# Two layers of attention and experts: one block, maxima as rows of the stacked queries, inverses of softmax sums on 8 columns

### What is the reference?

```python
q = apply_rope((xn @ wq + bq).reshape(B, S, 16, 16))
k = apply_rope((xn @ wk + bk).reshape(B, S, 16, 16))
v = (xn @ wv + bv).reshape(B, S, 16, 16)
scores = einsum('bshd,bthd->bhst', q, k) / sqrt(16)
scores = where(causal, scores, -inf)
probs = softmax(scores, axis=-1)
out = einsum('bhst,bthd->bshd', probs, v).reshape(B, S, 256)
return out @ wo + bo + residual
```

### What does the change do?

The two blocks become one: POOL clears the semaphores of layer 0's attention while layer 0's experts run, and each engine waits for that once instead of meeting at a barrier. The ring roundings of four of layer 1's chunks go ahead of the attention, the rest are placed otherwise in it. The three parts of the maxima are copied into spare rows of the stacked queries (half by ACT, half by DVE), against ones in the same rows of the stacked keys, so that the matmul of keys by queries adds them and L1407 goes. For three of the four stages the sums are taken as 8 columns, inverted there, and spread over the rows by 8 small matmuls; the last stage keeps its way. The residual sum and the low parts of three stages' outputs go from DVE to POOL. `o_raw` and `o_t` have two buffers. The host's constants follow.

```diff
@@ experts(): scalar stream
-            if c + look in rounded:
-                stream.high(act, first_chunk + c + look)
+            if c in rounded:
+                stream.high(act, first_chunk + rounded[c])
@@ rotary_attention()
+    row_sums = misc[:, P:P + NS * HPT]
+    spread_inv = misc[:, TQ:2 * TQ]
+    max_rows = lambda t, hh: q_stack[t % 3][32 * hh:32 * hh + TOPS, hh, :]
+    max_turned = lambda hh: misc.bitcast(bf16)[32 * hh:32 * hh + TOPS, 0:TQ]
...
     def gpsimd(pool):
...
+        pool.wait_ge(s["rot_lo"], 2)
         pool.wait_ge(s["xhat"], 1)
         pool.tensor_tensor(xhat[:, :, :], xhat[:, :, :], x[:, :, :], ALU.add).then_inc(s["xsum"], 1)
+        def low(t):
+            pool.wait_ge(s["o_hi"], t + 1)
+            pool.tensor_tensor(o_lo[:, t, :], o_t[t % 2][:, :], o_hi[:, t, :].bitcast(f32), ALU.subtract).then_inc(s["o_lo"], 1)
+        residual()
+        stream.low(pool, CH0 + NEXT, 3)
+        stream.low(pool, CH0 + NEXT + 1, 3)
+        low(0)
+        stream.low(pool, CH0 + NEXT + 2, 3)
+        low(1)
+        low(2)
+        stream.low(pool, CH0 + NEXT + 3, 3)
@@ scalar stream
+        for c in range(CH0 + NEXT, CH0 + RING - 2):
+            stream.high(act, c)
...
-            act.activation(k_stack[t % 3][:, :], stacks, ACT.Copy).then_inc(s["ks"], 1)
+            act.activation(k_stack[t % 3][:, :], stacks, ACT.Identity, bias=rope[:, R_ONES:R_ONES + 1]).then_inc(s["ks"], 1)
...
-            act.activation(mT[t % 2][:, :], misc.bitcast(bf16)[:, 0:TQ], ACT.Copy).then_inc(s["mT"], 1)
+            for hh in range(HPT // 2):
+                act.activation(max_rows(t, hh), max_turned(hh), ACT.Copy).then_inc(s["mT"], 1)
...
-                if u in (0, 5 if t < LAST else 2):
-                    stream.high(act, CH0 + 2 * t + (u > 0))
+                if (t, u) in ((2, 5), (3, 2)):
+                    stream.high(act, CH0 + RING + t - 4)
@@ vector stream
-        def scaled(part):
-            t, at = PARTS[part]
-            dve.wait_ge(s["sum_psum"], part + 1)
-            dve.reciprocal(rinv[:, at], sums_at(part)).then_inc(s["recip"], 1)
...
+        def maxima_turned(t):
+            dve.wait_ge(s["mT_psum"], t + 1)
+            for hh in range(HPT // 2, HPT):
+                dve.tensor_copy(max_rows(t, hh), max_turned(hh)).then_inc(s["mT_dve"], 1)
+        def inverse(t):
+            dve.wait_ge(s["sum_psum"], t + 1)
+            dve.reciprocal(row_inv[:, :, :].rearrange("p s h -> p (s h)"), row_sums).then_inc(s["recip"], 1)
+        def scaled(t):
+            dve.wait_ge(s["inv_psum"], t + 1)
+            if t >= 2:
+                dve.wait_ge(s["o_lo"], t - 1)
+            dve.tensor_tensor(o_t[t % 2][:, :], o_raw[t % 2][:, :], spread_inv, ALU.mult).then_inc(s["o_t"], 1)
...
-                    else:
-                        residual()
@@ tensor stream, keys(t, u)
-            for e, h in enumerate(hh):
-                pe.matmul(out[:, e, :], conb[:, M_ONE + h * P:M_ONE + (h + 1) * P], mT[t % 2][:, q0:], start=False, stop=False, skip_group_check=True)
...
+        def sums(t):
+            pe.wait_ge(s["o_raw"], t + 1)
+            if t >= 1:
+                pe.wait_ge(s["o_t"], t)
+            for i in range(NS):
+                last = pe.matmul(row_sums[:, i * HPT:(i + 1) * HPT], o_raw[t % 2][:, i * P:(i + 1) * P], rope[:, R_ROW:R_ROW + HPT],
+                                 start=True, stop=True, skip_group_check=True)
+            last.then_inc(s["sum_psum"], 1)
+        def inverses_spread(t):
+            pe.wait_ge(s["recip"], t + 1)
+            for i in range(NS):
+                for h in range(HPT):
+                    last = pe.matmul(spread_inv[32 * h:32 * h + 32, i * P:(i + 1) * P], row_inv[:, i, h:h + 1].broadcast_to([P, 32]), ident,
+                                     start=True, stop=True, tile_position=(0, 32 * h), skip_group_check=True)
+            last.then_inc(s["inv_psum"], 1)
...
+                if u == 1 and t >= 2:
+                    inverses_spread(t - 2)
-                if u == 2 and t >= 1:
+                if u == 3 and t >= 1:
                     sums(t - 1)
...
+                if u == 4 and t == LAST:
+                    inverses_spread(t - 1)
@@ build()
-            nc.clear_and_free_semaphores(first)
-            nc.all_engine_barrier()
...
+                experts0 = experts(nc, place, lasting, "x0", x, NT, psum, con, conb, stream, 0, CH0, small[0], E0, golden_route, (),
+                                   {c - (5 if c < CH0 else 4): c for c in range(RING, CH0 + NEXT)}, 4)
...
             @block.gpsimd
...
+                pool.wait_ge(stream.s["used"], 1)
+                for sem in first:
+                    last = pool.sem_clear(sem)
+                last.then_inc(cleared, 1)
+                for c in range(CH0, CH0 + NEXT):
+                    stream.low(pool, c, 3)
+                pool.wait_ge(stream.s["used"], CH0)
+                attention1["gpsimd"](pool)
...
             @block.vector
...
+                dve.wait_ge(cleared, 1)
+                attention1["vector"](dve, experts0["added"])
```

More of the change, by code:

```diff
@@ L51 @@
 EARLY, SOON = 2, 5
+NEXT = 4
 CENTER = float(1.0 / np.e)
@@ L587, in linear_attention, with experts @@
     return {"sync": sync, "gpsimd": gpsimd, "scalar": scalar, "vector": vector, "tensor": tensor, "added": added}
-def experts(nc, ctx, kept, tag, x, tiles, psum, con, conb, stream, first_chunk, chunks, small, n_exp, route_weights, rounded, look, ahead):
+def experts(nc, ctx, kept, tag, x, tiles, psum, con, conb, stream, first_chunk, chunks, small, n_exp, route_weights, early, rounded, ahead):
     n = tiles * P
@@ L1004 @@
            "k_psum q_psum v_psum v_sb pad k_prod q_prod k_rot q_rot rot_hi rot_lo ks_psum ks qs_psum qs_act qs_dve "
-           "score_psum max parts mT_psum mT key_psum prob ot_psum o_raw sum_psum recip o_t o_hi o_lo wo_psum x_out")
+           "score_psum max parts mT_psum mT mT_dve key_psum prob ot_psum o_raw picked residual sum_psum recip inv_psum o_t o_hi o_lo o_lo_last wo_psum x_out")
 def first_query(j):
@@ L1035, in rotary_attention @@
     mparts = sb("mparts", [P, NS, HPT, 32], bf16)
-    mT = [sb(f"mT{i}", [P, TQ], bf16) for i in range(2)]
-    o_raw, rinv, o_t = (sb(k, [P, TQ]) for k in ("o_raw", "rinv", "o_t"))
+    rinv = sb("rinv", [P, TQ])
+    o_raw, o_t = ([sb(f"{k}{i}", [P, TQ]) for i in range(2)] for k in ("o_raw", "o_t"))
+    row_inv = sb("row_inv", [P, NS, HPT])
     o_hi, o_lo = sb("o_hi", [P, NST, TQ], f32r), sb("o_lo", [P, NST, TQ], f32r)
@@ L1065, in gpsimd, with residual @@
         pool.memset(vs[:, :, :, DH1:DH1 + 1], 1.0).then_inc(s["pad"], 1)
+        pool.wait_ge(s["rot_lo"], 2)
         pool.wait_ge(s["xhat"], 1)
         pool.tensor_tensor(xhat[:, :, :], xhat[:, :, :], x[:, :, :], ALU.add).then_inc(s["xsum"], 1)
+        def residual():
+            pool.wait_ge(s["xsum"], 1)
+            for q in range(NS):
+                pool.tensor_scalar(pa[:, q, :], xhat[:, per_slot * q, :], pick(per_slot * q), None, ALU.mult).then_inc(s["picked"], 1)
+            for q in range(NS):
+                pool.tensor_scalar(pb[:, q, :], xhat[:, per_slot * q + 1, :], pick(per_slot * q + 1), None, ALU.mult).then_inc(s["picked"], 1)
+            pool.wait_ge(s["picked"], 2 * NS)
+            pool.tensor_tensor(pa[:, :, :], pa[:, :, :], pb[:, :, :], ALU.add).then_inc(s["picked"], 1)
+            pool.wait_ge(s["picked"], 2 * NS + 1)
+            pool.tensor_tensor(xo[:, :, :], pa[:, :, :], rows[:, D:2 * D].unsqueeze(1).broadcast_to([P, NS, D]), ALU.add).then_inc(s["residual"], 1)
+        def low(t):
[9 more added lines that the diff above has]
+        stream.low(pool, CH0 + NEXT + 3, 3)
     def scalar(act):
@@ L1111, in finished_raw @@
             act.wait_ge(s["ot_psum"], NT * t + NT * at.stop // TQ)
-            if t >= 1:
-                act.wait_ge(s["o_t"], t)
-            act.activation(o_raw[:, at], outs(t, at), ACT.Copy).then_inc(s["o_raw"], 1)
+            if t >= 2:
+                act.wait_ge(s["o_t"], t - 1)
+            act.activation(o_raw[t % 2][:, at], outs(t, at), ACT.Copy).then_inc(s["o_raw"], 1)
         def finished_hi(part):
@@ L1118, in finished_hi @@
             act.wait_ge(s["o_t"], part + 1)
-            act.activation(o_hi[:, t, at], o_t[:, at], ACT.Copy).then_inc(s["o_hi"], 1)
+            act.activation(o_hi[:, t, at], o_t[t % 2][:, at], ACT.Copy).then_inc(s["o_hi"], 1)
         k_stacked(0)
@@ L1139, in scalar @@
                     maxima_turned(t + 1)
-                if u == 5 and 1 <= t < LAST:
-                    finished_hi(t - 1)
-                if u in (0, 5 if t < LAST else 2):
-                    stream.high(act, CH0 + 2 * t + (u > 0))
+                if u == (5 if t < LAST else 4) and t >= 2:
+                    finished_hi(t - 2)
+                if (t, u) in ((2, 5), (3, 2)):
+                    stream.high(act, CH0 + RING + t - 4)
+        finished_hi(LAST - 1)
         finished_raw(LAST + 1)
@@ L1180, in rest @@
```

(198 more changed lines are left out.)

15 lines of the change are left out of this document (7 added, 8 removed).

### What did one profiled run look like?

One profiled execution on the slowest core, in us unless ns is written; L12 is line 12 of the kernel. 1 busy time (PEld: TensorE's weight loads), 2 busy tenths in 40 slices (PEclk: granted clock), 3 DMA queues, 4 the chain that ended last, 5 costly groups with the idle time before them and its releaser, 6 DMA issues.

```text
span 269.3 us, 4560 instructions; the slowest of 8 cores (264.9 to 269.3 us)
## 1 busy us (share of the span) xinstructions
PE 241.7 (90%) x1681; PEld 189.8 (70%) x1681; DVE 183.9 (68%) x411; ACT 125.9 (47%) x248; POOL 111.4 (41%) x104
## 2 busy tenths in 40 slices
PE   6698598799999999997699799999888989999994
PEld 2677375387787888897277355655565979999994
DVE  4696476859796758462787757677475979974482
ACT  3474945233435353431312436684823637666441
POOL 6424780110998445300131030632810339998300
PEclk9799889999999999999799959999999999999998
DMA  5999300590023232338200000000008903660001
GB/s 131 266 306 310 133 2 0 215 261 4 0 66 109 66 113 71 107 99 223 90 0 0 0 2 0 4 1 0 2 0 225 290 14 102 171 177 24 2 0 39
DMA packets 10165, 24.41 MB, mean 91 GB/s; under 512 B 1824, under 2 KB 3360, under 8 KB 10016
## 3 DMA queue, kind: packets, MB, share of 16 engines
q1 hardware_dynamic: 10144, 24.13, 30.4%
HBM read 23.86 MB, written 0.26 MB: 90 GB/s over the span
## 4 chain that ended last, share of the span: by engine, by line
PE 35%; DVE 12%; ACT 2%; issue 2%; DVEq 0%; ACTq 0%
PE psum L70 7%; PE psum L71 7%; PE psum L72 6%; PE psum L1404 3%; PE psum L1379 2%; PE psum L1420 2%; PE psum L1407 2%; DVE a_mx L1238 1%; DVE a_rinv L1258 1%; PE psum L1382 1%; PE psum L797 1%; PE psum L1409 1%; PE psum L79 1%; PE psum L1355 1%; DVE x_gat L729 1%
## 5 line engine op out<-in xcount | busy, mean ns | idle before, releaser
L163 POOL TENSOR_TENSOR ring_lo<-ring_raw,ring_hi 128x256 fp32r<-128x256 f32 (+2 forms) x72 | 83.4, 1190 | 103.8 <-ACT ring_hi L157 69.9
L70 PE MATMUL psum<-x_xT_hi,ring_hi 128*128 128x256 f32 (+1 forms) x166 | 56.8, 342 | 0.4 <-POOL ring_lo L163 0.4
L71 PE MATMUL psum<-x_xT_lo,ring_hi 128*128 128x256 f32 (+1 forms) x166 | 53.6, 323 | 0.0
L72 PE MATMUL psum<-x_xT_hi,ring_lo 128*128 128x256 f32 (+1 forms) x166 | 53.5, 322 | 0.0
L753 DVE TENSOR_TENSOR x_h_lo<-x_h,x_h_hi 128x256 fp32r<-128x256 f32 (+1 forms) x41 | 41.5, 1012 | 1.2 <-ACT x_h_hi L678 1.1
L660 ACT ACTIVATE x_sil<-psum 128x256 f32<-128x256 f32 (+1 forms) x41 | 18.9, 467 | 45.1 <-PE psum L72 45.1
L729 DVE TENSOR_TENSOR x_gat<-psum,x_sil 128x256 f32<-128x256 f32 (+1 forms) x41 | 21.5, 525 | 24.3 <-PE psum L72 23.6
L157 ACT ACTIVATE ring_hi<-ring_raw 128x768 fp32r<-128x768 f32 x41 | 33.7, 840 | 2.9 <-DMA ring_raw<-in_f 2.7
L70 PEld LDWEIGHTS psum<-x_xT_hi,ring_hi 128*128 128x128 f32 x166 | 31.5, 190 | 3.0 <-POOL ring_lo L163 0.7
L72 PEld LDWEIGHTS psum<-x_xT_hi,ring_lo 128*128 128x128 f32 x166 | 31.2, 188 | 2.8
L71 PEld LDWEIGHTS psum<-x_xT_lo,ring_hi 128*128 128x128 f32 x166 | 31.3, 188 | 2.3
(11 more groups left out here) (303 smaller groups left out, 433.0 us busy)
## 6 DMA issues: line engine op xcount, KB each, us to landing
ring_raw<-in_f SPq DMA_DIRECT2D x41, 384.0 KB, 4.1
l_rope<-in_rope SPq DMA_DIRECT2D x1, 1090.0 KB, 9.3
e_sel<-in_sel SPq DMA_DIRECT2D x1, 800.0 KB, 14.7
l_w_raw<-in_w SPq DMA_DIRECT2D x1, 768.0 KB, 4.2
con<-in_con SPq DMA_DIRECT2D x1, 528.5 KB, 9.1
x<-in_x SPq DMA_DIRECT2D x2, 256.0 KB, 3.2
a_w_raw<-in_w SPq DMA_DIRECT2D x1, 512.0 KB, 7.7
e_sel<-in_sel SPq DMA_DIRECT2D x1, 512.0 KB, 9.4
```

What stands on the lines that cost most here:

```text
L70: pe.matmul(out, w_hi, x_hi, start=first, stop=False, skip_group_check=True)
L71: pe.matmul(out, w_hi, x_lo, start=False, stop=False, skip_group_check=True)
L72: return pe.matmul(out, w_lo, x_hi, start=False, stop=last, skip_group_check=True)
L163: last = pool.tensor_tensor(self.of(c).lo[:, part], self.of(c).raw[:, part], self.of(c).hi[:, part].bitcast(f32), ALU.subtract)
```

### How long did it take before?

| what | us |
|---|---|
| median of 3 runs (270.13 to 270.97) | 270.76 |
| the profiled execution's own time | 271.06 |
| its span on the slowest core | 269.3 |
| PE busy | 241.7 (90%) |
| DVE busy | 183.9 (68%) |
| ACT busy | 125.9 (47%) |
| POOL busy | 111.4 (41%) |

### What did the forecast say?

PE, busy 90% of the span, was taken to bound the kernel where the change acts. Terms of -2.2 - 5.8 + 0.4 - 1.3 - 0.9 + 1.8 + 0.5 gave -7.5 us; with some coming back, 263.9 us, range 260.5 to 267.3.

### Faster or slower?

New time over old: 1.0107, so slower.

The changed kernel took 273.56 us (median of 4 runs, 273.2 to 273.83), beside 270.87 us for the kernel before on the same chip: a ratio of 1.0107, with a 95% interval of 1.0074 to 1.0140. The forecast was 263.9 us. Where later runs hold executions in which one half of the chip was disturbed by a lower clock, their medians here are those of the undisturbed ones.

What follows compares the result with a forecast made beforehand.

Steps and rivals of the forecast that it cites:

- 1.3 us gained on these waits: Rotary attention, inverses and raw outputs: PE's waits of 0.6 us for the reciprocal and 0.9 for raw outputs shrink, 1.3 gained.
- The residual and the low parts on POOL should be hidden: Residual sum and low parts moved from DVE to POOL: claimed to be hidden, with no time added in the sum.
- The border: Between layer 0's last matmul and DVE's first addition: of a 2.4 us gap, 2.2 us counted as gained.
- The matmuls by ones: L1407 in the rotary attention: 0.24 us for each of 24 units, 0.45 in the first ones; all goes, 5.8 us.
- some giving back: After the -7.5 us sum: some comes back as waits for DVE's maxima, which PE now reaches sooner.
- The spread of the inverses: Spreading the inverses over the rows: 16 instructions of 128 columns, 0.59 us in the chain, three times, plus 1.8 us.
- The copies of the maxima into rows: Two copies on ACT instead of one, which the first stage waits for: plus 0.4 us.
- The new sums: Softmax sums on PE: the old cost 1.9 us, the new, mostly weight loads, about 1.0.
- The four roundings put ahead: Four more roundings on ACT among layer 0's last chunks, one ahead of the last chunk's high part: plus 0.5 us allowed.
- a slower kernel: Blocked ACT and POOL queues delay high or low parts, PE's clock falls longer: over 8 us back, 273 us; chance 0.07.

### Why was the prediction wrong?

The forecast was 263.9 us, 6.9 less than before; the kernel took 273.56, 2.7 more.

**The main cause: where DVE's product stood.** The change lets PE's new softmax sums wait until DVE has multiplied the previous raw outputs by their spread inverses. In DVE's order that product stood behind two maxima and the split of the maxima, which themselves waited for scores that PE computes after the new spread. PE stood still for 1.8 us in the third stage, and then ran at its lower clock (1.2 GHz): the stage took 11.6 to 12.4 us on the eight cores instead of 9.8 to 9.9. With only that product moved ahead of the two maxima the stage took 8.7 us at the full clock, and the kernel 268.87 us, 3.6 us less by the ratios. The forecast had counted 1.3 us gained on these waits, because it read the waits that the old order had (0.6 us for the reciprocal, 0.9 for the raw outputs) and took them away, and didn't follow what the new waits stood behind. That is the step that failed. Most of the loss is the wait and not the clock: on one core of the kernel with only the residual back on DVE the same wait came without a fall of the clock, and the stage took 10.7 us. Of the two old waits, the one for the raw outputs went, and the one for the inverses became 0.8 us.

**The second cause: small DVE operations beside POOL.** "The residual and the low parts on POOL should be hidden", said the forecast. POOL itself had time for them. But the split of the first maxima, four operations of 8 columns, went from 0.8 to 3.1 us while POOL worked on the residual and the ring, and PE's wait for it from 1.7 to 3.9 us. With the residual back on DVE alone the four took 0.7 us and the kernel 270.91 us, 2.0 us less by the ratios. At the border the same happened to an operation on two columns: 0.17 us before, 1.57 beside a ring chunk and three memsets, and 0.34 or 0.35 on seven cores once the memsets came later and only the ring chunk was left (271.88 us, 0.9 less by the ratios). The Trainium skill describes this in "SBUF — State Buffer", section "Who interferes with whom": DVE and GpSimd share one pair of ports as an exclusive lock, and a DVE operation with two SBUF inputs contends for it with a GpSimd instruction that reads SBUF, as a copy, cast or `tensor_scalar` in a 2-port mode does with any; whoever issues first has the pair for the whole instruction, and the other blocks. The traces agree. It also says that on trn2 `tensor_reduce` never contends, and DVE's maxima kept their 0.69 us beside POOL.

The trace of the kernel before already held this, in layer 0's experts. Core 6, POOL and then DVE (start us, us):

```profile
71.97 3.84 POOL L116 TENSOR_TENSOR l_w_lo<-l_w_raw,l_w_hi 128x1536 fp32r<-128x1536 f32 x1
```

```profile
73.56 2.80 DVE L753 TENSOR_TENSOR x_h_lo<-x_h,x_h_hi 128x512 fp32r<-128x512 f32 x1
...
92.88 0.68 DVE L753 TENSOR_TENSOR x_h_lo<-x_h,x_h_hi 128x512 fp32r<-128x512 f32 x1
```

The same subtraction, with both inputs in SBUF, takes 0.68 us when POOL stands still as it starts, and 2.80 us when it starts inside a POOL instruction of 3.84 us: it ends 0.55 us after that instruction.

**The border.** Forecast 2.2 us gained: the gap between PE's last matmul and DVE's first addition went from 2.38 to 0.10 us, so the term was right, but 1.4 us of it went into the operation that waited for POOL.

**The matmuls by ones.** Forecast 5.8 us gained, as 0.24 us for each of 24 units, because these matmuls stand in the chain of waits. In the chain of core 6 they stand only 18 times, with 4.7 us together; the forecast had filled in the other six. With matmuls of zeros in their place, in the kernel with the product sooner, the residual on DVE and the memsets later, the time rose by 3.4 us. The direction was right and the size too large. The forecast had named some giving back, as waits for DVE's maxima, but let only 0.6 us in all for it.

**Smaller terms.** The spread of the inverses takes 0.57 us each time, as forecast (0.6). The copies of the maxima into rows, for which 0.4 us was added, make PE wait 0.9 us in the first stage where it waited 0.5. The new sums were to take 1.0 us instead of 1.9; they are busy for 1.9 us in the changed kernel and for 1.6 at the full clock, so that at most 0.3 of the 0.9 us was there. The four roundings put ahead, for which 0.5 us was allowed, cost nothing to be seen: from the first statistics of layer 0's experts to PE's last matmul of the layer it is 79.4 us (46.4 to 125.8), and was 79.5 (46.8 to 126.3).

**The sum.** With the product sooner, the residual on DVE and the memsets later the kernel took 265.65 us, ratio 0.9806 to before. So the rest of the change brings 5.0 us, which is within the forecast's range, and 8.1 us were lost in three choices of place and order: the product's, the residual's and the memsets'. The forecast had given 7% to a slower kernel, with 273 us for it. That this is nearly the measured time is chance: it was to come from high or low parts that are late behind ACT and POOL, and PE's wait for the low parts of weights was 0.6 us in the changed kernel and 0.4 before. The clock did fall for longer, but behind waits for DVE.

Open: whether the sums need to wait for the product at all was not tried, since only the order was changed. Nor is it shown why the lower clock behind one and the same wait lasts 3.4 us on some cores, 6.8 on others, and on one didn't come.

### What carries over to other kernels?

When a change adds a wait, write down what stands ahead of the awaited instruction in its engine's queue, and what that waits for in turn; the old trace's waits say nothing of it. Before work moves to POOL because POOL is idle, look at what DVE does in that stretch: here each short operation of a serial chain from SBUF to SBUF waited for a POOL instruction, while the reductions from PSUM lost nothing. The time that matmuls have in the chain of waits is not what their removal brings: 5.8 us of pieces were worth 3.4 us here. And before a gain is read from one core's stage, look at the others: the slowest core may have been the one whose clock was low.

### What did the runs show of the hardware?

- On core 6 of the changed kernel an operation on 8 columns took up to 1.08 us beside POOL's work, and 0.17 to 0.20 without it. The first ended at 154.40 us, 0.04 us after the last instruction of the residual on POOL; the other three took 0.63 to 0.66 us, a little less than one piece of POOL's ring work, of which six took 4.13 us.
- At the border one operation waited for several POOL instructions in a row (the end of a ring chunk and three memsets, 127.65 to 129.22 us), and not only for the one that ran when it came. The memsets read nothing.
- One and the same idle stretch of 1.83 us on PE was followed by 1.2 GHz for about 3.4 us on six cores and about 6.8 us on two. On one core of the kernel with the residual back on DVE it was followed by no fall of the clock at all: the third stage took 10.7 us there, 11.3 to 11.5 on five cores where the clock fell, and 8.7 without the idle stretch.
